# A one-core graph attention layer: new engine orders and plain loads in its first stage, and the last row loads and stores issued by GpSimd

### What is the reference?

```python
h = jnp.maximum(_layernorm(x, axis=-1), 0.0)     # x: 4096 x 256, float32
HQ = h @ W_Q; HK = h @ W_K                       # weights 256 x 256
scores = (HQ @ HK.T) * adj / sqrt(256)           # adj: 4096 x 4096, float32
out = x + softmax(scores, axis=1) @ (h @ W_V)
```

### What does the change do?

Loads of x and of the weights take plain rows (1 KB each) instead of interleaved ones, and the transposes read and write plain blocks. The first group of x is still loaded in halves; the second group is now issued ahead of all three weights. ScalarE's and VectorE's lists of the first stage are put in a new order. TensorE's list is left as it is. At the end, three stores and two loads of rows go from the sync engine's queue to GpSimd.

```diff
-    x_groups = x.rearrange("(g p b) d -> g p b d", p=P, b=BPC)
-    x_halves = x.rearrange("(h p b) d -> h p b d", p=P, b=BPC // 2)
+    x_groups = x.rearrange("(g b p) d -> g p b d", p=P, b=BPC)
...
             def load_weight(n, w):
-                sp.dma_start(w_in[:, n, :, :], w.rearrange("(p c) n -> p c n", p=P)).then_inc(w_loaded[n], 16)
-            sp.dma_start(x_rows[:, 0, 0:HALF], x_halves[0]).then_inc(x_first_loaded, 16)
-            sp.dma_start(x_rows[:, 0, HALF:BPC], x_halves[1]).then_inc(x_loaded[0], 16)
-            load_weight(0, w_v)
+                sp.dma_start(w_in[:, n, :, :], w.rearrange("(c p) n -> p c n", p=P)).then_inc(w_loaded[n], 16)
+            sp.dma_start(x_rows[:, 0, 0:HALF], x_groups[0][:, 0:HALF]).then_inc(x_first_loaded, 16)
+            sp.dma_start(x_rows[:, 0, HALF:BPC], x_groups[0][:, HALF:BPC]).then_inc(x_loaded[0], 16)
             for g in range(1, GROUPS):
                 sp.dma_start(x_rows[:, g], x_groups[g]).then_inc(x_loaded[g], 16)
                 if g == 1:
+                    load_weight(0, w_v)
                     load_weight(1, w_q)
                     load_weight(2, w_k)
...
             transpose_own(0, 0)
             transpose_own(0, 1)
-            store_tile(LOOPS, 4)
             transpose_own(0, 2)
             transpose_own(0, 3)
-            load_residual(LOOPS, 6)
-            transpose_own(1, 0)
-            store_tile(LOOPS, 5)
-            transpose_own(1, 1)
-            transpose_own(1, 2)
-            load_residual(LOOPS, 7)
-            transpose_own(1, 3)
-            store_tile(LOOPS, 6)
+            for q in range(PAIRS):
+                transpose_own(1, q)
             store_tile(LOOPS, 7)
-            sp.wait_ge(stored, 16 * TILES)
+            sp.wait_ge(stored, 16 * (TILES - 3))
+            sp.wait_ge(stored_late, 16 * 3)
...
+            def store_tile(t):
+                pool.wait_ge(out_ready, t + 1)
+                nc.gpsimd.dma_start(out[t * P:(t + 1) * P, :], x_out[:, t % 2, :]).then_inc(stored_late, 16)
+            def load_residual(t):
+                pool.wait_ge(stored_late, 16 * (t - TILES + 3))
+                nc.gpsimd.dma_start(x_out[:, t % 2, :], x_tiles[t]).then_inc(res_late[t % 2], 16)
             q = PAIRS - 1
             pool.wait_ge(high_done, PAIRS * (TILES - 2))
             nc.gpsimd.tensor_tensor(parts[:, q % 2, 1, :], prob[:, (TILES - 3) % ABUFS, q * PAIR:(q + 1) * PAIR],
                                     parts[:, q % 2, 0, :], ALU.subtract).then_inc(low_pool, 1)
+            store_tile(TILES - 4)
+            load_residual(TILES - 2)
+            store_tile(TILES - 3)
+            load_residual(TILES - 1)
+            store_tile(TILES - 2)
...
-                keys = h_half(k).rearrange("p d (n b) -> p d n b", b=HALF)
                 for d in range(DC):
                     for b in range(HALF):
-                        last = nc.tensor.transpose(keys[:, d, :, b], x_columns[:, 0, k * HALF + b, :, d], ident[:])
+                        last = nc.tensor.transpose(h_half(k)[:, d, b * P:(b + 1) * P],
+                                                   x_rows[:, 0, k * HALF + b, d * P:(d + 1) * P], ident[:])
...
             normalise_half(1)
             h_high_half(0)
             std_of(1)
+            h_high_half(1)
+            normalise(1)
+            act.wait_ge(w_transposed, 1)
+            nc.scalar.copy(wq_t[:].rearrange("p a b -> p (a b)"), ps_o[:, 0, :]).then_inc(wq_t_ready, 1)
             act.wait_ge(w_transposed, 1)
             nc.scalar.copy(wk_t[:].rearrange("p a b -> p (a b)"), ps_o[:, 1, :]).then_inc(wk_t_ready, 1)
-            act.wait_ge(w_transposed, 1)
-            nc.scalar.copy(wq_t[:].rearrange("p a b -> p (a b)"), ps_o[:, 0, :]).then_inc(wq_t_ready, 1)
-            normalise(1)
-            h_high_half(1)
             std_of(2)
+            h_high(1)
             std_of(3)
-            h_high(1)
             normalise(2)
+            v_high(0)
+            std_of(4)
+            h_high(2)
+            normalise(3)
             high_product()
-            v_high(0)
-            normalise(3)
-            h_high(2)
-            std_of(4)
+            v_high(1)
+            h_high(3)
             g_high(0, 0, ps_s[:, 0, BANK:PAIR])
-            v_high(1)
             normalise(4)
-            h_high(3)
             std_of(5)
             v_high(2)
+            h_high(4)
             std_of(6)
-            h_high(4)
             normalise(5)
             v_high(3)
-            h_high(5)
             std_of(7)
             normalise(6)
+            h_high(5)
             normalise(7)
             h_high(6)
             v_high(4)
+            h_high(7)
             nc.scalar.activation(table_warm[:, 1:2], ln_eps[:], ACT.Exp)
-            h_high(7)
+            v_high(5)
             g_high(0, 1, ps_g[:, 1, :])
-            v_high(5)
...
             bias_of(0, 0)
+            g_high(0, 2, ps_g[:, 0, :])
             exp_pair(0, 0, 0)
             high_parts(0, 0, 0)
+            v_high(6)
             exp_pair(0, 0, 1)
             high_parts(0, 0, 1)
-            v_high(6)
             exp_pair(0, 0, 2)
+            v_high(7)
             high_parts(0, 0, 2)
             exp_pair(0, 0, 3)
-            v_high(7)
-            g_high(0, 2, ps_g[:, 0, :])
             high_parts(0, 0, 3)
...
             identity()
             stats_half(0)
             stats_half(1)
+            rstd_half(0)
+            rstd_half(1)
+            stats(1)
             dve.wait_ge(w_loaded[0], 16)
             largest(0, w_in[:, 0])
-            rstd_half(0)
-            rstd_half(1)
+            rstd_of(1)
+            h_low_half(0)
             weight_scale(0)
-            stats(1)
-            h_low_half(0)
-            rstd_of(1)
+            h_low_half(1)
             stats(2)
             stats(3)
+            rstd_of(2)
+            h_low(1)
+            rstd_of(3)
             dve.wait_ge(m_product, 1)
             largest(1, m_product_out)
-            rstd_of(2)
-            h_low_half(1)
+            stats(4)
+            v_low(0)
+            rstd_of(4)
             weight_scale(1)
-            h_low(1)
-            rstd_of(3)
+            h_low(2)
+            score_scales()
             low_product()
-            v_low(0)
-            stats(4)
-            h_low(2)
+            v_low(1)
+            h_low(3)
             g_low(0, 0, ps_s[:, 0, BANK:PAIR])
-            rstd_of(4)
-            v_low(1)
             stats(5)
-            h_low(3)
             stats(6)
             v_low(2)
             rstd_of(5)
+            rstd_of(6)
             h_low(4)
             stats(7)
-            rstd_of(6)
             v_low(3)
             rstd_of(7)
+            scale_pair(0, 0)
             h_low(5)
-            scale_pair(0, 0)
             scale_pair(0, 1)
             h_low(6)
             v_low(4)
-            score_scales()
             scale_pair(0, 2)
             h_low(7)
             g_low(0, 1, ps_g[:, 1, :])
             scale_pair(0, 3)
             v_low(5)
+            g_low(0, 2, ps_g[:, 0, :])
...
-                dve.wait_ge(res_loaded[b], lin(i, 16 * UNROLL // 2, 16 * (j // 2 + 1)))
+                if isinstance(i, int) and UNROLL * i + j >= TILES - 2:
+                    dve.wait_ge(res_late[b], 16)
+                else:
+                    dve.wait_ge(res_loaded[b], lin(i, 16 * UNROLL // 2, 16 * (j // 2 + 1)))
...
+            low_parts(0, 0, 0)
             scale_pair(1, 0)
-            low_parts(0, 0, 0)
+            v_low(6)
             low_parts(0, 0, 1)
-            v_low(6)
             scale_pair(1, 1)
+            v_low(7)
             low_parts(0, 0, 2)
-            g_low(0, 2, ps_g[:, 0, :])
-            v_low(7)
             scale_pair(1, 2)
```

More of the change, by code:

```diff
@@ L147, in gnn_layer @@
         stored = sem("stored")
+        stored_late = sem("stored_late")
+        res_late = [sem(f"res_late{b}") for b in range(2)]
         ident_step = sem("ident_step")
@@ L230, in gnn_layer @@
         w_max_rows = (ps_s[:, 0, BANK:BANK + P], ps_s[:, 0, BANK + P:BANK + 2 * P])
-        x_columns = x_rows.rearrange("p g b (n d) -> p g b n d", d=DC)
-        def h_keys(g):
-            return h_bank(g).rearrange("p d (n b) -> p d n b", b=BPC)
         def h_half(k):
@@ L508, in transpose_h @@
                     for b in range(BPC):
-                        last = nc.tensor.transpose(h_keys(g)[:, d, :, b], x_columns[:, g, b, :, d], ident[:])
+                        last = nc.tensor.transpose(h_bank(g)[:, d, b * P:(b + 1) * P],
+                                                   x_rows[:, g, b, d * P:(d + 1) * P], ident[:])
                 last.then_inc(ht_full, 1)
```

### Where does the old version spend its time?

How to read it: one execution, slowest core, us unless ns; L and a number is a source line. 1 busy time by engine, 2 the same in 40 slices (tenths; PEclk the granted TensorE clock), 3 DMA queues, 4 the chain that set the end, 5 groups by cost and what they waited for, 6 DMA issues and landing times. The chain is left out here.

```text
span 699.9 us, 12242 instructions
## 1 busy us (share of the span) xinstructions
PE 691.4 (99%) x3985; PEld 390.3 (56%) x3985; DVE 498.1 (71%) x1029; ACT 428.0 (61%) x663; POOL 151.2 (22%) x158
## 2 busy tenths in 40 slices
PE   8999999999999999999999999999999999999997
PEld 6775545555555555555555555555555555555556
DVE  7978556676776777677777767777676777777791
ACT  6866514766574667666565675567557665657680
POOL 2999860302002020301102030200303020020000
PEclk9999999999999999999999999999999999999999
DMA  8927966999999999999999999999999999999597
GB/s 329 360 94 146 204 139 136 215 211 222 221 216 237 211 216 227 224 225 212 230 216 223 223 231 214 230 212 226 230 214 230 204 224 227 232 223 168 111 191 150
DMA packets 295640, 147.92 MB, mean 211 GB/s; under 512 B 269504, under 2 KB 277696, under 8 KB 295616
## 3 DMA queue, kind: packets, MB, share of 16 engines
q1 hardware_dynamic: 295616, 147.62, 98.4%
HBM read 76.28 MB, written 4.19 MB: 115 GB/s over the span
## 5 line engine op out<-in xcount | busy, mean ns | idle before, releaser
L638 PE MATMUL ps_o<-v_hl,parts_t 128*128 128x512 f16 x960 | 324.7, 379 | 0.0
L640 PE MATMUL ps_o<-v_hl,parts_t 128*128 128x256 f16 x960 | 261.7, 273 | 0.0
L1283 DVE TENSOR_TENSOR parts<-prob,parts 128x1024 f16<-128x1024 f32 x119 | 152.6, 1282 | 107.0 <-ACT parts L978 106.9
L968 ACT ACTIVATE prob<-prob,exp_bias,exp_scale 128x1024 f32<-128x1024 f32 x128 | 158.7, 1240 | 1.1
L638 PEld LDWEIGHTS ps_o<-v_hl,parts_t 128*128 128x128 f16 x960 | 93.9, 98 | 111.8 <-DMA parts_t<-parts 0.3
L978 ACT CAST parts<-prob 128x1024 f16<-128x1024 f32 x120 | 125.6, 1046 | 30.6 <-DMA parts_t<-parts 28.8
L1234 DVE CUSTOM_DVE_ANT_0 prob<-ps_s,prob,p_max 128x512 f32<-128x512 f32 x154 | 115.1, 747 | 27.2 <-issue 20.2
L1012 ACT COPY ps_s<-ps_s 128x512 f32<-128x512 f32 x56 | 31.9, 570 | 155.5 <-DVE p_max L1234 150.7
L640 PEld LDWEIGHTS ps_o<-v_hl,parts_t 128*128 128x128 f16 x960 | 93.9, 98 | 34.3
L401 POOL TENSOR_TENSOR gf<-gf 128x128 f32<-128x128 f32 x14 | 12.8, 914 | 449.4 <-ACT gf L986 449.4
L579 PE MATMUL ps_s<-ht_hi,ga 128*128 128x512 f16 x168 | 63.7, 379 | 0.6 <-DVE p_max L1221 0.3
(11 more groups left out here) (161 smaller groups left out, 893.4 us busy)
## 6 DMA issues: line engine op xcount, KB each, us to landing
prob<-in_adj_dram SPq DMA_DIRECT2D x128, 512.0 KB, 4.6
x_out<-in_x_dram SPq DMA_DIRECT2D x32, 128.0 KB, 4.2
out_dram<-x_out SPq DMA_DIRECT2D x32, 128.0 KB, 4.4
prob<-in_x_dram SPq DMA_DIRECT2D x7, 512.0 KB, 8.5
parts_t<-parts SPq DMA_TRANSPOSE x120, 5.5
prob<-in_x_dram SPq DMA_DIRECT2D x2, 256.0 KB, 2.8
w_in<-in_L_gnn_W_V_dram SPq DMA_DIRECT2D x1, 256.0 KB, 5.5
w_in<-in_L_gnn_W_Q_dram SPq DMA_DIRECT2D x1, 256.0 KB, 6.5
```

Source lines behind the costliest of these rows:

```text
L638: nc.tensor.matmul(ps_o[:, j % 2, :], parts_t[:, q, 0, col, :], v_hl[:, m, :], start=(m == 0), stop=False)
L640: last = nc.tensor.matmul(ps_o[:, j % 2, 0:D], parts_t[:, q, 1, col, :], v_hl[:, m, 0:D], start=False, stop=(m == TILES - 1))
L968: nc.scalar.activation(v, v, ACT.Exp, bias=exp_bias[:, j % 2:j % 2 + 1], scale=exp_scale[:, 0:1], accum_out=p_sum[:, j % UNROLL, q:q + 1]) ...
L1283: nc.vector.tensor_tensor(parts[:, q % 2, 1, :], prob[:, j % ABUFS, q * PAIR:(q + 1) * PAIR], parts[:, q % 2, 0, :], ALU.subtract).then_in ...
```

### What were the times without the change?

| | before |
|---|---|
| median of three runs | 700.71 us (700.0 to 701.45) |
| profiled execution | 701.85 us, span 699.9 us |
| TensorE matmuls busy | 691.4 us, 99% of the span |
| VectorE, ScalarE, GpSimd busy | 498.1, 428.0, 151.2 us |
| TensorE busy in 0 to 10, 10 to 20, 20 to 30, 30 to 40, 40 to 50 us | 7.20, 9.68, 9.73, 9.80, 10.00 us |
| TensorE busy in 660 to 680, 680 to 700 us | 19.11, 16.21 us |
| VectorE busy in 10 to 20, 20 to 30 us | 9.63, 9.66 us |
| granted TensorE clock | 1.00 in the windows of the first 60 us, 0.98 in the last 20 us |
| TensorE's waits for transposes by DMA after 655 us | 0.9 us for the last tile's, 0.6 us for the tile before it |

### What was predicted before the run?

TensorE was taken to bound the kernel, hardly waiting after the first 25 us. Delays of 1.8, 2.9, 3.4, 5.0 and 2.2 us sum to 15.3; 700.7 + 15.3 - 1.3 = 714.7 us, between 708 and 721.

### What happened to the run time?

The edit cost 3.7% of the run time.

| | before | after |
|---|---|---|
| median of five runs | 700.71 us (700.0 to 701.98) | 729.09 us (723.09 to 729.27) |
| ratio to the kernel before | | 1.0374, 95% interval 1.0331 to 1.0417 |
| profiled execution | 701.85 us, span 699.9 us | 725.48 us, span 723.7 us |
| first score product on TensorE starts | 25.30 us | 45.72 us |
| first weighing of values starts (`ps_o<-v_hl,parts_t`) | 67.38 us | 89.65 us |

What follows compares the result with a forecast made beforehand.

Steps and rivals of the forecast that it cites:

- the first weight maximum: VectorE, first stage: stands behind group 1's statistics and a later load; first spread at 9.8 instead of 7.98 us, +1.8 us.
- the weight product: TensorE, first stage: ScalarE copies the transposed weights later, so it starts near 17 instead of 12.29 us, another +2.9 us.
- the second maximum: VectorE, first stage: formerly taken at once, now behind four steps; second spread near 23.7 instead of 15.60 us, +3.4 us.
- the scaled product: First stage: waits for `project_v(0)`, `v_low(0)`, `h_high(2)` and `normalise(3)`; TensorE's wait at 19.92 us ends near 33, +5.0 us.
- the split of the first score operand: First stage, last delay: `g_high` stands behind `v_high(1)` and `h_high(3)`, +2.2 us.
- could also lower its clock: Error source named for TensorE: new idle stretches might lower its clock; no size was given.
- The end: Kernel's end: sync queue loses five issues; of TensorE's 0.9 and 0.6 us transpose waits, about 1.3 us can come back.
- the first term: First stage, VectorE: group 1's statistics and a later load delay the first spread from 7.98 to 9.8 us, +1.8 us.

### Why the direction was right and the size wrong

The forecast was 714.7 us, between 708 and 721 us; the kernel took 729.1 us. The main cause of the 28 us is that the new orders of ScalarE and VectorE make TensorE, which bounds this kernel, wait for the feeding steps of its own unchanged list. With those orders alone in the old kernel it took 726.54 us beside 702.6 us; with everything else changed and the old orders kept, 705.69 us. The loss has two parts: the waits, and TensorE working at half clock after them.

- **The waits were sized rightly, to about 0.4 us each.** The prediction followed the semaphores through the three lists and added four delays (1.8 us to the first weight maximum, 2.9 us to the weight product, 3.4 us to the second maximum, 5.0 us to the scaled product) and 2.2 us for the split of the first score operand: 15.3 us. In the changed kernel the first spread of the weight maximum started at 9.97 instead of 7.98 us, 2.0 us later. Where matmuls without a use filled the waits and the clock stayed at 1.00, the four steps behind it grew by 2.5, 3.2, 4.6 and 2.4 us beside the old kernel. Together that is 14.7 us. The first score product started at 40.80 us there, against 25.30 us in the old kernel and 40.6 us by the forecast's sum. That this agrees to 0.2 us is in part luck, as some 1.6 us of it are matmuls without a use that ran past the first wait.
- **The step that failed: the clock was left out of the sum.** The prediction said only that new idle stretches "could also lower its clock" and put nothing for it. In the changed kernel the granted clock was 0.70 between 8 and 10 us, 0.50 between 10 and 14 us and between 20 and 22 us, 0.53 between 36 and 38 us and 0.57 between 46 and 50 us. In the profiled execution the first score product started at 45.72 us, 20.4 us later than in the old kernel. Of these 14.7 us are the waits and 5.7 us the half clock. The part from there to the first weighing took 43.93 us where it had taken 42.08 us, another 1.9 us; with the waits filled it took 42.27 us, so 1.7 us of that go with the clock. Over the timed runs, filling the waits lowered the ratio from 1.0374 to 1.0259, about 8 us. By the page "TensorE: Matmul & The Clock Gate" of the Trainium skill (Part 1, the HAM clock gate) the array's clock passes at half rate, 1.2 GHz, after idleness, and the levels are two; the trace agrees, with 0.50 and 1.00 in whole stretches and values between only where the clock changed within a stretch. It did not fall at every wait: the one of 3.45 us ahead of the second spread left it at 1.00.
- **The end was forecast to give back 1.3 us and gave nothing.** Moving stores and loads to GpSimd alone gave 703.1 us beside 702.6 us, a ratio of 1.0011 (0.9998 to 1.0025). The profile puts TensorE's waits at the end down to the landing of the transposes, and in the old kernel the DMA engines were busy in the stretches before (shares of 1.03 to 1.42); that this is why fewer issues on the sync queue gained nothing is argued, not tried. In the profiled executions these waits grew: 1.5 us in the old kernel and 2.2 us with only the orders changed, which both have the old end, and 2.8 to 3.9 us in the six kernels with the new one. The Trainium skill says (its first page, "Trainium Kernel Development and Optimization", Key Constraints) that DMAs issued from the queues of SyncE, ScalarE and GpSimd run on the same DMA engines, and that issuing from several saves only issue time; the times agree, as five issues moved to GpSimd gained nothing.
- **The later V weight counted, as part of the first term.** With the old orders, the new loads cost 2.6 us (705.69 us beside 703.1 us for the new end alone): the first spread waits 3.05 instead of 1.79 us, and the clock falls there as well. How much of it is the 1 KB rows and how much the later place of the V weight was not tried apart.

For the profiled execution the account is: waits 14.7, half clock up to the first score product 5.7, from there to the first weighing 1.9 (nearly all of it clock), the end and the rest 1.5 us, in all 23.8 us. The median of the timed runs lies 3.6 us above that execution, and the old kernel's median lies 1.1 us below its own profiled execution, which makes the 28 us. Those nearest the median show a mean clock of 0.981 to 0.984 against 0.988, which for a span near 727 us would be about 12 to 14 us of missing clock against 8.7 us; that fits, but no trace of such a run was taken, and the cause of these 3.6 us stays open. By the ratios the same account reads: 18 us for the kernel with its waits filled (0.0259 x 701), of which 15.5 us are the later start of the first score product, the 1.6 us of matmuls without a use included, and 2.4 us longer waits at the end, and 8 us gained by the full clock: 26 us.

### What carries over to other kernels?

When engines run fixed lists, a list can't be reordered for its own good: walk the bounding engine's list and ask, for each of its waits, what now stands ahead of the step that ends it. Then price each new wait for its length, and for the work behind it at half clock; here some 15 us of waits brought 7 to 8 us more. A single feeding step moved earlier can be worth little: with ScalarE's copies of the transposed weights put back to their early place, the first score product came no earlier (45.93 instead of 45.72 us). Putting the maximum, the scaling and the split of the weight product back to their early places, the chain with the longest wait behind it, gave some 11 us (1.0374 - 1.0214 of 701 us).

### What did the runs show of the hardware?

- In the changed kernel the clock fell to 0.50 late in, or within 1 us behind, TensorE's waits of 3.88, 2.92, 5.12 and 3.04 us, and stayed at 1.00 through the one of 3.45 us. With the maximum and the scaling of the weight product put back to their early places, it stayed at 1.00 behind a wait of 3.04 us. With the old orders and the new loads, a wait of 3.05 us ahead of the first spread brought 0.89 in the first ten microseconds and 0.77 in the next ten; with only the end changed, one of 1.79 us there left it at 1.00 for 20 us. Near the end of that kernel waits of 0.99 and 2.60 us were followed by 0.57 over 4 us. So in these traces the length of a wait alone does not say whether the clock falls.
- 164 added matmuls that compute nothing, in front of TensorE's waits, made the changed kernel faster by about 1.1% (ratios 1.0374 and 1.0259).
- Executions of the changed kernel spread from 723.09 to 729.27 us (five runs), with the waits filled from 719.46 to 721.49 us (four). That the waits make the spread is not shown: with the weight copies put back the waits are as long, and four runs lie between 723.52 and 725.56 us.
- Stores of 128 KB issued by GpSimd landed after 4.9 us in the changed kernel, and after 5.8 us where only the end was changed; the old kernel's in the same part, from the sync queue, after 3.0 us (medians).
